# Residual added by TensorE into the output bank, statistics read from PSUM, copies moved to ScalarE

### What is the reference?

```python
# L0: x = ln1(x + self(x)); x = ln2(x + cross(x, ctx)); x = ln3(x + moe(x)), 8 experts, top 2
# L1: 8-bit fake-quantised attention
h1 = _ln(x, ln1_g, ln1_b)
x = _attn(h1, h1, ...) + x
h2 = _ln(x, ln2_g, ln2_b)
x = _attn(h2, context, ...) + x
h3 = _ln(x, ln3_g, ln3_b)
hg = h3 @ ff_w1 + ff_b1
a, g = jnp.split(hg, 2, axis=-1)
x = a * jax.nn.gelu(g, approximate=False) @ ff_w2 + ff_b2 + x
# L2: causal attention, 16 heads of 64, keys and values from the context, plus residual
# L3: x + self(ln(x)); x + cross(ln(x), ctx); x + mlp(ln(x)) with gelu
```

### Which lines change?

The step `rx` is new: TensorE multiplies `xb` by the identity into the bank of the last product, ahead of the last value product (attention) or of the second hidden tile (feed-forward). The last product then accumulates onto it. VectorE's residual add is gone; only the last layer has a copy from PSUM. The statistics read the PSUM bank, ScalarE copies that bank to `x` once they are read, and `xn` waits for the copy. The second half of `hT` is written by ScalarE where the layer has a LayerNorm. In self attention that isn't wide, the first half of the output product (`wh`) stands ahead of the last `fin` and `tro`.

```diff
@@ -166,7 +166,10 @@
                 kind = word.rstrip("0123456789")
                 out.append((kind, L) + ((int(word[len(kind):]),) if len(kind) < len(word) else ()))
             out += fill.pop(0) if fill else []
-    return out + [x for f in fill for x in f] + [("fin", L, 1), ("tro", L, 1)] + ([] if L.cross or L.wide else [("wh", L)]) + [("wo", L)]
+    last = out.index(("av", L, L.slots - 1))
+    out.insert(last, ("rx", L))
+    out += [x for f in fill for x in f] + ([] if L.cross or L.wide else [("wh", L)])
+    return out + [("fin", L, 1), ("tro", L, 1), ("wo", L)]
 
 
 def hidden_steps(L, gap=(), after=(), fill=()):
@@ -174,6 +177,8 @@
     fill = list(fill)
     out = [("ln", L)] + list(gap) + [("trx", L, 0), ("trx", L, 1), ("xb", L)] + list(after)
     for m in range(FT + 2):
+        if m == 1:
+            out.append(("rx", L))
         if m < FT:
             out += [("fg", L, m), ("fa", L, m)] if L.kind == "geglu" else [("fa", L, m)]
         if m >= 2:
@@ -444,18 +449,40 @@
 
         def wait_x(eng, L):
 
+            B = BEFORE.get(L.name)
             if L is L0SA:
                 eng.wait_ge(s["x_in"], 16)
             elif L is L0LN:
                 eng.wait_ge(s["y_free"], plan.y["ew", "moe", E - 1] + 1)
+            elif B is L0LN:
+                eng.wait_ge(s["xn_done"], plan.normed["ln", B.name] + 1)
+            elif "o" in B.w:
+                wait_full(eng, ("wo", B.name))
             else:
-                B = BEFORE[L.name]
-                if B is L0LN:
-                    eng.wait_ge(s["xn_done"], plan.normed["ln", B.name] + 1)
-                elif "o" in B.w:
-                    wait_emptied(eng, ("wo", B.name))
-                else:
-                    eng.wait_ge(s["y_free"], plan.y["fx", B.name] + 1)
+                eng.wait_ge(s["y_full"], plan.y["fx", B.name] + 1)
+
+        def x_of(L):
+
+            B = BEFORE.get(L.name)
+            if B in (None, ROUTE, L0LN):
+                return x[:]
+            return (ring_bank(("wo", B.name)) if "o" in B.w else Y[0])[0:T, 0:D]
+
+        def copies_x(L):
+            return L.pre and BEFORE[L.name] not in (ROUTE, L0LN)
+
+        def x_mark(L):
+
+            B = BEFORE[L.name]
+            return ring_mark(("wo", B.name)) if "o" in B.w else s["y_free"]
+
+        def wait_copied(eng, L):
+
+            B = BEFORE[L.name]
+            if "o" in B.w:
+                wait_emptied(eng, ("wo", B.name))
+            else:
+                eng.wait_ge(s["y_free"], plan.y["fx", B.name] + 1)
 
         def wait_hT(eng, L, kind="trx"):
 
@@ -590,6 +617,16 @@
                             wait_x(pe, L)
                         kt, = a
                         pe.transpose(to[:, 0:T], src[:, kt * 128:(kt + 1) * 128], ident[0:T, 0:T]).then_inc(s["ring_full"], 1)
+                    elif kind == "rx":
+
+                        pe.wait_ge(s["xb_done"], plan.xb["xb", L.name] + 1)
+                        if "o" in L.w:
+                            key = ("wo", L.name)
+                            if not L.cross:
+                                wait_bank(pe, key)
+                            pe.matmul(ring_bank(key)[0:T, 0:D], ident[0:T, 0:T], xb[:], start=not L.cross, stop=False)
+                        else:
+                            pe.matmul(Y[0][0:T, 0:D], ident[0:T, 0:T], xb[:], start=True, stop=False)
                     elif kind in ("q", "k", "k2", "fg", "fa"):
 
                         m, = a
@@ -740,14 +777,15 @@
                             wait_weight(pe, L.w["o"])
                         wait_emptied(pe, ("tro", L.name, half))
                         for kt in range(half * nk // 2, (half + 1) * nk // 2):
-                            last = pe.matmul(to[0:T, 0:D], OT[:, kt, :], wtile(L.w["o"], kt, 0, D), start=kt == 0, stop=kt == nk - 1)
+                            last = pe.matmul(to[0:T, 0:D], OT[:, kt, :], wtile(L.w["o"], kt, 0, D),
+                                             start=kt == 0 and L.cross, stop=kt == nk - 1)
                         if half:
                             last.then_inc(s["ring_full"], 1)
                     elif kind == "f2":
                         m, = a
                         wait_emptied(pe, ("fa", L.name, m))
                         wait_weight(pe, L.w["w2"])
-                        last = pe.matmul(Y[0][0:T, 0:D], hid[:, 0, m, :], wtile(L.w["w2"], m, 0, D), start=m == 0, stop=m == FT - 1)
+                        last = pe.matmul(Y[0][0:T, 0:D], hid[:, 0, m, :], wtile(L.w["w2"], m, 0, D), start=False, stop=m == FT - 1)
                         if m == FT - 1:
                             last.then_inc(s["y_full"], 1)
                     elif kind == "eh":
@@ -807,6 +845,15 @@
                         act.wait_ge(s["cols_in"], 16)
                     elif kind == "tables":
                         act.wait_ge(s["tables_done"], 1)
+                    elif kind == "trx" and L.pre and a[0] == 1:
+
+                        wait_full(act, key)
+                        act.activation(hT[:, 1, :], frm[:, 0:T], ACT.Identity, bias=col(L.pre[1], 1), scale=col(L.pre[0], 1)
+                                       ).then_inc(ring_mark(key), 1)
+                    elif kind == "ln" and copies_x(L):
+
+                        act.wait_ge(s["stat_read"], plan.norm[key] + 1)
+                        act.activation(x[:], x_of(L), ACT.Copy).then_inc(x_mark(L), 1)
                     elif kind in ("ve", "kce", "vce") and L.quant:
 
                         ringkey, p, n, which = quant_source(st)
@@ -1035,27 +1082,31 @@
                     elif kind in ("ln", "cl"):
 
                         i, slot = plan.norm[key], kind == "cl"
-                        src, dst = (ctok, ctok) if slot else (x, xn)
                         if slot:
                             dve.wait_ge(s["ctok_in"], 16)
+                            src = ctok[:]
                         else:
                             wait_x(dve, L)
-                        link(dve.bn_stats(stats[:, slot, :], src[:]))
+                            src = x_of(L)
+                        dve.bn_stats(stats[:, slot, :], src).then_inc(s["stat_read"], 1)
+                        dve.wait_ge(s["stat_read"], i + 1)
                         link(dve.bn_aggr(mv[:, slot, :], stats[:, slot, :]))
-                        r = nrm[:, slot, :]
-                        dve.tensor_scalar(r[:, 0:1], mv[:, slot, 1:2], EPS, None, ALU.add).then_inc(s["stat_done"], 1)
+                        dve.tensor_scalar(nrm[:, slot, 0:1], mv[:, slot, 1:2], EPS, None, ALU.add).then_inc(s["stat_done"], 1)
                         if slot:
                             continue
+                        mean, rstd = mv[:, 0, 0:1], nrm[:, 0, 1:2]
                         if L is L0LN:
 
                             dve.wait_ge(s["rows_in"], 16)
-                            link(dve.scalar_tensor_tensor(xn[:], src[:], mv[:, slot, 0:1], row(L.pre[0]), ALU.subtract, ALU.mult))
+                            link(dve.scalar_tensor_tensor(xn[:], src, mean, row(L.pre[0]), ALU.subtract, ALU.mult))
+                            dve.wait_ge(s["rstd_done"], i + 1)
+                            dve.scalar_tensor_tensor(x[:], xn[:], rstd, row(L.pre[1]), ALU.mult, ALU.add).then_inc(s["xn_done"], 1)
+                            continue
+
+                        if copies_x(L):
+                            wait_copied(dve, L)
                         dve.wait_ge(s["rstd_done"], i + 1)
-                        if L is L0LN:
-                            dve.scalar_tensor_tensor(x[:], xn[:], r[:, 1:2], row(L.pre[1]), ALU.mult, ALU.add).then_inc(s["xn_done"], 1)
-                        else:
-                            dve.tensor_scalar(dst[:], src[:], mv[:, slot, 0:1], r[:, 1:2], ALU.subtract, ALU.mult
-                                              ).then_inc(s["xn_done"], 1)
+                        dve.tensor_scalar(xn[:], x[:], mean, rstd, ALU.subtract, ALU.mult).then_inc(s["xn_done"], 1)
                     elif kind == "cln":
 
                         i = plan.norm["cl", L.name]
@@ -1065,6 +1116,8 @@
                     elif kind in ("trx", "ctr"):
 
                         kt, = a
+                        if kind == "trx" and L.pre and kt == 1:
+                            continue
                         wait_full(dve, key)
                         dst = (cnT if kind == "ctr" else hT)[:, kt, :]
                         if L.pre:
@@ -1246,14 +1299,9 @@
                         else:
                             ins = dve.tensor_copy(dst, src)
                         ins.then_inc(ring_mark(key), 1)
-                    elif kind == "wo":
-                        wait_full(dve, key)
-                        dve.wait_ge(s["xb_done"], plan.xb["xb", L.name] + 1)
-                        dve.tensor_tensor(x[:], frm[0:T, 0:D], xb[:], ALU.add).then_inc(ring_mark(key), 1)
-                    elif kind == "fx":
+                    elif kind == "fx" and L is L3FF:
```

(5 more changed lines are left out.)

### Where does the old version spend its time?

How to read it: one execution, slowest core, us unless ns; L and a number is a source line. 1 busy time by engine, 2 the same in 40 slices (tenths; PEclk the granted TensorE clock), 3 DMA queues, 4 the chain that set the end, 5 groups by cost and what they waited for, 6 DMA issues and landing times.

```text
span 292.0 us, 5239 instructions; the slowest of 8 cores (286.3 to 292.0 us)
## 1 busy us (share of the span) xinstructions
PE 240.4 (82%) x1794; PEld 198.8 (68%) x1794; DVE 180.4 (62%) x469; ACT 139.2 (48%) x405; POOL 27.1 (9%) x68
## 2 busy tenths in 40 slices
PE   0997699849999999974594997998978868799796
PEld 0765478639999999752462786887856545579575
DVE  2456579767678767677658984434563663689510
ACT  2174178525444445367613994426360370378411
POOL 0001200020000000012112440100000001000010
PEclk9999989957999999997568555799999995799759
DMA  6999999995189999996000000000000000000000
GB/s 130 229 211 284 292 295 295 283 272 177 54 268 307 291 309 316 303 320 212 0 2 1 1 3 0 1 2 0 0 2 0 2 1 0 2 1 2 0 2 16
DMA packets 23033, 35.67 MB, mean 122 GB/s; under 512 B 1960, under 2 KB 19568, under 8 KB 22384
## 3 DMA queue, kind: packets, MB, share of 16 engines
q1 hardware_dynamic: 23008, 35.35, 41.9%
HBM read 35.23 MB, written 0.11 MB: 121 GB/s over the span
## 4 chain that ended last, share of the span: by engine, by line
PE 51%; DVE 16%; ACT 15%; issue 12%; POOL 2%; DMA 2%; SPq 1%; DVEq 0%; ACTq 0%; POOLq 0%
PE ring L605 9%; PE ring L764 8%; ACT P L880 8%; PE attn_out L775 7%; PE ring L743 4%; PE turned L687 4%; PE ring L664 4%; ACT P L890 3%; PE attn_out L750 3%; DMA attn_w<-in_L_xattn_sa_wq_dram 2%; ACT P_turned L901 2%; PE attn_out L723 2%; DVE P_turned L1201 2%; PE ring L672 2%; DVE negm L1174 2%
## 5 line engine op out<-in xcount | busy, mean ns | idle before, releaser
L687 PE MATMUL turned<-ident,P 112*125 112x112 f32 (+1 forms) x208 | 41.8, 323 | 5.7 <-ACT P L890 2.8
L687 PEld LDWEIGHTS turned<-ident,P 112*125 112x125 f32 (+1 forms) x208 | 33.1, 207 | 15.6 <-DVE P_turned L1201 5.6
L880 ACT ACTIVATE P<-ring,negm 112x112 f32<-112x112 f32 (+1 forms) x80 | 34.8, 449 | 17.4 <-DVE negm L1174 16.7
L1174 DVE TENSOR_REDUCE negm<-ring 112x1 f32<-112x375 f32 (+1 forms) x44 | 24.5, 561 | 10.8 <-PE ring L672 5.9
L1201 DVE TENSOR_TENSOR P_turned<-turned,P_turned 125x336 f16<-125x336 f32 (+1 forms) x44 | 23.4, 533 | 7.3 <-ACT P_turned L901 7.3
L664 PE MATMUL ring<-keys_context_plain,keys_self 128*112 128x375 f16 x96 | 23.3, 361 | 3.6 <-DVE keys_self L1120 3.5
L764 PEld LDWEIGHTS ring<-hT,late_w 128*128 128x128 f32 x192 | 25.4, 206 | 0.2
L764 PE MATMUL ring<-hT,late_w 128*128 128x112 f32 x192 | 25.1, 288 | 0.0
L981 POOL TENSOR_TENSOR nrm<-nrm,neghalf 112x1 f32<-112x1 f32 x11 | 6.2, 568 | 196.3 <-DVE nrm L1046 196.3
L901 ACT ACTIVATE P_turned<-turned 125x336 f16<-125x336 f32 (+1 forms) x44 | 21.1, 479 | 2.3 <-PE turned L687 2.1
L880 ACT ACTIVATE P<-ring,negm,dmul 112x112 f32<-112x112 f32 (+1 forms) x32 | 17.6, 562 | 6.8 <-POOL negm L989 6.8
(11 more groups left out here) (184 smaller groups left out, 483.6 us busy)
## 6 DMA issues: line engine op xcount, KB each, us to landing
late_w<-in_L_xattn_e_w_dram SPq DMA_DIRECT2D x12, 1024.0 KB, 14.5
ff_w<-in_L_xattn_e_w_dram SPq DMA_DIRECT2D x2, 1024.0 KB, 15.4
attn_w<-in_L_xattn_e_w_dram SPq DMA_DIRECT2D x2, 1024.0 KB, 11.4
late_w<-in_L_xattn_wkv_dram SPq DMA_DIRECT2D x1, 2048.0 KB, 12.9
ff_w<-in_L_xattn_ff_w_dram SPq DMA_DIRECT2D x1, 2048.0 KB, 12.2
rows<-in_rows_dram SPq DMA_DIRECT2D x1, 1680.0 KB, 17.2
ff_w<-in_L_xattn_ff_w_dram SPq DMA_DIRECT2D x1, 1024.0 KB, 16.2
attn_w<-in_L_xattn_wq_dram SPq DMA_DIRECT2D x1, 1024.0 KB, 12.6
```

The costliest lines, as they stand in the source:

```text
L687: last = pe.transpose(TP[j % 2][0:w, i * T:(i + 1) * T], P[0:T, j % NP, i * w:(i + 1) * w], ident[0:T, 0:T])
L880: last = act.activation(P[0:T, j % NP, cs], frm[0:T, cs], ACT.Exp, bias=negm[:, j % 4, i:i + 1], scale=scale, accum_out=sums[:, parity(L), ...
L1174: dve.tensor_reduce(negm[:, j % 4, 0:L.per], src, AX.X, ALU.max, negate=True).then_inc(s["max_done"], 1)
```

### What were the times without the change?

| | |
|---|---|
| median of 3 runs | 293.72 us (293.35 to 296.14) |
| profiled execution | 293.8 us, span 292.0 us on the slowest core |
| busy, TensorE matmul / weight load | 240.4 us (82%) / 198.8 us (68%) |
| busy, VectorE / ScalarE / GpSimd | 180.4 us (62%) / 139.2 us (48%) / 27.1 us (9%) |
| chain that ended last | PE 51%, DVE 16%, ACT 15%, issue 12% |
| granted TensorE clock, slowest core | 0.865 of full |

### What happened to the run time?

Slower: a run takes 1.2% more time than it did.

The kernel became slower: 298.13 us median against 294.93 us for the kernel before on the same occasion, a ratio of 1.0124 with a 95% interval of 1.0073 to 1.0175. At 293.9 us that is 3.6 us. The medians are of all executions, slow ones with them (one of the four before took 312.7 us), while ratios and intervals are of the fast ones alone, so a ratio is not the quotient of the two medians beside it.

What follows compares the result with a forecast made beforehand. Between layers the kernel was taken as one chain, held by differing engines. Gains of 2.1 us against costs: 293.7 - 2.1 + 2.1 + 1.0 + 0.2 + 1.0 = 295.9 us; predicted 295.6 us, range 292.6 to 298.4.

Steps and rivals of the forecast that it cites:

- within 1%: Whole kernel: time within 1% of the kernel before, chance 0.63.
- slower by over 1%: Whole kernel: more than 1% slower than the kernel before, chance 0.29.
- The gain of the direct statistics: Layer boundaries: reading PSUM directly returns 0.46 us where VectorE holds the chain, little elsewhere; 1.1 us in all.
- The second copy to hT: Nine places: splitting this copy onto ScalarE gains about 0.1 us each, 1.0 us in all.
- The router: Ahead of the router: first expert's weight split stands behind ScalarE's copies, so VectorE and routing start 1.0 us late.
- The identity product elsewhere: Product exceeds TensorE's gap at most attention layers, costing 2.1 us for six; two busy feed-forward layers cost 1.0 us.
- The output half moved ahead: Output half-product ahead of the turn: finds a gap shorter than itself, costing 0.2 us.

### Why was the prediction wrong?

It forecast 295.6 us with "within 1%" as likeliest: 1.9 us above the 293.72 us it started from. The kernel came out 1.24% slower, 3.6 us. That is in the class "slower by over 1%", which had a chance of 0.29. Its own sum came to 295.9 us. The measured median of 298.13 us lies just inside the range (292.6 to 298.4). The side was right, and the size was short by about half: two terms were missing or had the wrong sign, and two others, too dear by about 1.2 us together, hid part of that. So the nearness of the forecast is in part luck. Below, "at equal clock" means a difference that is left by a straight-line fit, over the cores of all profiled kernels, of length against time at 1.2 GHz. Such a sum over the stages behind the first layer is known to about 0.6 us.

**The main cause.** The change gave its new work to engines that run their programs in order, ahead of work that the chain waits for. Three places make the loss. TensorE's new product of xb and the identity waits in the first layer for a tile that depends on a load. Elsewhere it is longer than the gap it was put into. ScalarE's half of hT holds back ScalarE's own next pieces. With the identity product left out everywhere the kernel took 294.24 us against 293.86 for the kernel before (ratio 1.0005). With hT wholly back on VectorE it took 295.43 (1.0031). With both undone, and the output half too, it took 292.49 (0.9955). Without the identity product the residual isn't added at all, so these two kernels show what it costs and are no kernels to keep. The parts don't add up: at equal clock behind the first layer the identity product gave back 2.1 us, the copies to hT 1.8 and the output half 0.4 when undone one at a time, 4.3 in all, and 3.3 when undone together. The Trainium skill, "PSUM — Partial Sum Buffer", section "Engine vs sequencer instructions", says that ScalarE's queue is strict FIFO and that matmuls start in program order. The traces agree: TensorE stood for 2.31 us ahead of the identity product while a value product that needed nothing more was next.

**The gain of the direct statistics: right in kind, a little smaller.** The argument was that 0.46 us come back at the two boundaries that VectorE holds and little elsewhere, 1.1 us in all. The kernel with only that part of the change was 0.8 us below the one before at equal clock behind the first layer (1.3 us by its ratio). At the two boundaries, which end the first feed-forward and the wide attention, it was 0.34 and 0.38 us.

**The first layer: the step that was missing.** The prediction priced the identity product by its length and by TensorE's gap, and put nothing for a wait. It didn't ask when the tile that it reads is ready. That tile waits for the bias rows, which came from HBM at 21.8 to 24.7 us on the eight cores. On the profiled core TensorE stood still for 2.31 us ahead of the product. Before, the add needed it only behind the last output product. Now it was needed ahead of the last value product, with normalisation, transpose and output product still to come. The stage grew from 24.17 to 25.29 us on the median core and from 25.01 to 29.16 on the worst; on the four worst cores the granted clock in it fell to 0.87 or 0.88 besides, from 0.93 or more. With the product fed from x instead, it took 23.89 and at most 24.75 us, and the whole kernel 296.37 us (1.0049, 1.0005 to 1.0093), 2.2 us less than the change by the ratio, though the two intervals overlap.

**The second copy to hT: the step that failed.** The prediction said that splitting it onto ScalarE gives 0.1 us at each of nine places, 1.0 us. Moving all nine back saved 1.8 us at equal clock behind the first layer and 2.7 us by the ratio (1.0124 to 1.0031, intervals just apart: 1.0073 to 1.0175 and 0.9993 to 1.0069); moving back only the one ahead of the router saved 0.9 and 0.6. So the other eight show no gain. By these sums they lost 0.9 us, little more than the 0.6 to which the sums are known; with fits made stage by stage and added up both runs save 1.4 us, so the size of that loss isn't settled. The clearest place is the first feed-forward stage, 0.28 us shorter at equal clock with the copies back. The copy takes 0.44 us on ScalarE and 0.39 on VectorE, so little was to be won, and behind it in the program stand ScalarE's evictions. In the first feed-forward layer ScalarE used to copy its part of a later layer's values (`values_self`) ahead of hT. Timeline of the kernel before:

```profile
186.04 0.38 ACT L865 ACTIVATE values_self<-ring 112x256 f16<-112x256 f32 x1 [0.70 <-PE ring L612]
186.14 0.69 DVE L1071 TENSOR_SCALAR hT<-ring,cols 128x112 f32<-128x112 f32 x2 [0.88 <-PE ring L592]
...
186.68 1.24 PE L605 MATMUL ring<-hT,ff_w 128*128 128x112 f32 x8 [0.48 <-DVE hT L1071]
186.75 0.42 DVE L1153 TENSOR_TENSOR values_self<-ring,values_self 112x256 f16<-112x256 f32 x1
```

and of the kernel after:

```profile
189.73 0.44 ACT L851 ACTIVATE hT<-ring,cols 128x112 f32<-128x112 f32 x1 [0.70 <-PE ring L619]
190.08 0.37 ACT L912 ACTIVATE values_self<-ring 112x256 f16<-112x256 f32 x1
190.18 1.48 PE L642 MATMUL ring<-hT,ff_w 128*128 128x112 f32 x8 [0.48 <-DVE hT L1124]
190.48 0.42 DVE L1206 TENSOR_TENSOR values_self<-ring,values_self 112x256 f16<-112x256 f32 x1 [0.45 <-ACT values_self L912]
```

VectorE's part of the value eviction now starts 0.30 us behind TensorE's first product (0.07 before), and the first four products take 1.48 us for 1.24. The second product of the pair takes the ring bank that this eviction frees, so it has to wait for it; that last link is read from the order of the program and wasn't tried alone.

**The router: right, a little too dear.** Forecast 1.0 us, since the split of the first expert's weights would stand behind ScalarE's hT copy. Measured 0.75 us (7.17 to 7.92), and 7.17 again with only that one copy moved back.

**The identity product elsewhere: right in kind, too dear in attention.** Forecast 2.1 us in six attention layers (there are seven; which is left out isn't said) and 1.0 in two feed-forwards. Leaving it out saved 2.1 us at equal clock behind the first layer, where 3.1 were forecast if the six are those. The two feed-forwards gave 0.45 and 0.46 us of it, as forecast, and the wide attention nothing, so the attention layers were too dear. One identity product was priced at 0.52 and 0.97 us, as half of a group that follows others; from its start to its end it mostly took 0.60 to 0.67 us at the higher clock and 1.06 to 1.17 us at the lower. In the last feed-forward it cost 0.4 us with the clock at 1.00, and in the quantised self attention it put the last value product back by 0.50 us.

**The output half moved ahead: too small to settle.** Forecast 0.2 us of loss. Putting it back made the last transpose 0.25 us earlier and gave 0.4 us at equal clock, but the kernel's time (1.0148, 1.0101 to 1.0194) isn't to be told from that of the change.

Left open is 0.60 us of the first cross attention at equal clock, of which 0.35 remain even with only the statistics and the copy of x changed, where cores scatter by 0.2 us.

### What carries over to other kernels?

Before an operation is moved to an engine with idle time, look in that engine's program for what stands behind it, and ask when each of its inputs is ready: a wait that was harmless at the end of a stage stops everything behind it when the reader moves forward. Test the parts of a change apart; here the direct statistics, with the add left out, were worth 0.45%, and the parts beside them cost more than three times as much. Where the clock differs between cores, compare a stage at equal clock or on cores that had the same, before a difference is given to the edit.

### What did the runs show of the hardware that was not expected?

- A plain copy of 112 x 256 from PSUM took VectorE 424 ns, and the add of PSUM and SBUF that it replaced 425 ns. At the very end of the kernel the residual in PSUM saved nothing, while its product cost TensorE 0.4 us in the same stage.
- The cores spent 64 to 85 us behind the first layer at a granted clock of one half (1.2 GHz), and one microsecond more of it went with 0.30 us more time (0.42 in the last feed-forward). The Trainium skill, "TensorE: Matmul & The Clock Gate", section "Terms", gives the penalty as the throttled time multiplied by what the clock lacks. At half clock that is 0.5 us per microsecond, an estimate by that page; the measured 0.30 is less. That other engines held the chain in part of that time would explain it and wasn't tried.
- Such stretches moved between kernels that differ by one copy. The last self attention ran at full clock (18.07 us) on six of eight cores with hT back on VectorE and on one of eight in the change (on six of the others 20.5 us with about 7 us at 1.2 GHz). Whether the edit causes that or only shifts the phase was not settled.
- Writing xn starts 0.74 to 0.76 us after VectorE's last operation where it was 0.66 to 0.69 (0.83 for 0.75 behind the first layer), although ScalarE's copy was done before: some 0.07 us at each boundary that now has the additional wait.
